# Attention keys transposed by VectorE in 32 x 32 squares, scores contracted over 32 partitions, and other issuers for residual rows and output stores

### What does this kernel compute?

```python
def _L0_xattn_ref(query, key):
    a = jnp.einsum('bqd,bkd->bqk', query, key)
    e = jax.nn.softmax(a, axis=-1)
    return jnp.einsum('bqk,bkd->bqd', e, key)
x = _layernorm(x + _L0_attn_ref(x, ...), axis=-1)         # mixer, unchanged
x = _layernorm(x + _L0_xattn_ref(x, ctx_4096), axis=-1)   # keys are the values too
x = _layernorm(x + _L0_ffn_ref(x, ...), axis=-1)
```

### Which lines change?

VectorE transposes the keys within squares of 32 x 32, so keysT holds channels in blocks of 32 partitions: block row r of 32 partitions has the keys that lay in those partitions. The scores of each block row are a product over 32 partitions, into a PSUM bank of its own, in 16 steps over the channels. ScalarE copies the transposed queries once for each block row, and evacuates x2 and two thirds of the transposed probabilities. The keys arrive in a ring of six units, each a third of a pair. Residual rows go from SBUF to SBUF, and they and the output stores are begun by GpSimd; the sync engine begins keys alone in the loop. Below is the core of the diff; routines that lose only their loop form, and the old ones, are left out.

```diff
--- before.py
+++ after.py
+KR, KB = 3, 4
+RING = 6
+UNIT = KB * DM
+SQ, NB = 32, 16
+LOWEST = -3.0e38
...
-        keys = sb("keys", [P, 2, 2, KJ, DM], f32, att)
-        keysT = sb("keysT", [P, 2, 2, KEYS], f32, att)
+        ring_a = sb("ring_a", [P, KR, 2, UNIT], f32, att)
+        keysT = sb("keysT", [P, 2, NB, KJ, SQ], f32, att)
         x1p = sb("x1p", [P, 2, DM], f32, att)
-        qT = sb("qT", [P, KT, P], f32, att)
-        probs = sb("probs", [P, KEYS], f32, att)
+        qT = sb("qT", [P, KT, 4, P], f32, att)
+        ring_b = sb("ring_b", [P, RING - KR, 2, UNIT], f32, att)
+        probs = sb("probs", [P, KJ, P], f32, att)
         probsT = sb("probsT", [P, KJ, P], f32, att)
         x2 = sb("x2", [P, 2, DM], f32, att)
...
-        scores = bank[:, 0:3, 0:KEYS // 3]
-        kt_bank = [bank[:, 3, :], bank[:, 4, :]]
+        scores = bank[:, 0:4, 0:KJ * SQ]
+        turn = bank[:, 4, :]
...
+            def load_unit(unit):
+                u, r = unit // KR, unit % KR
+                src = A["context"][2 * u:2 * u + 2, :, r * UNIT:(r + 1) * UNIT]
+                for lo, hi in ((0, 112), (112, KP)):
+                    sp.dma_start(piece(unit)[lo:hi], src[:, lo:hi, :].rearrange("q p n -> p q n")
+                                 ).then_inc(unit_loaded[slot_of(unit)], 16)
+                if unit < RING:
+                    sp.dma_start(piece(unit)[KP:P], src[:, 0:P - KP, :].rearrange("q p n -> p q n")
+                                 ).then_inc(unit_loaded[slot_of(unit)], 16)
+            load_unit(0)
+            load_unit(1)
+            load_unit(2)
+            for unit in range(KR, RING):
+                load_unit(unit)
+            for u in range(PAIRS):
+                if 1 <= u < PAIRS - 1:
+                    for r in range(KR):
+                        sp.wait_ge(s["v_mm"], KR * (u - 1) + r + 1)
+                        load_unit(KR * (u + 1) + r)
...
+            pool.wait_ge(s["p_done"], GROUPS * CT)
+            pool.wait_ge(s["m_hi_done"], GROUPS * CT)
+            pool.wait_ge(s["hd_done"], 2 * GROUPS * CT)
+            g_.memset(x1p[:].rearrange("p a d -> p (a d)"), 0.0).then_inc(s["x1p_zero"], 1)
+            def load_x1(u):
+                at_least(pool, s["z2_done"], u - 1)
+                at_least(pool, s["q_tr"], u - 1)
+                lo, hi = 2 * LEN * u, 2 * LEN * (u + 1)
+                pool.wait_ge(s["x1_set"], (hi - 1) // P + 1)
+                for q in range(2):
+                    at, end = lo + LEN * q, lo + LEN * (q + 1)
+                    row = PAD * q
+                    while at < end:
+                        n = min(end, (at // P + 1) * P) - at
+                        g_.dma_start(x1p[row:row + n, u % 2, :], acc[at % P:at % P + n, at // P, :]
+                                     ).then_inc(x1_loaded[u % 2], 16)
+                        at, row = at + n, row + n
+            def store(u):
+                pool.wait_ge(s["out_ready"], u + 1)
+                for q in range(2):
+                    g_.dma_start(A["out"][(2 * u + q) * LEN:(2 * u + q + 1) * LEN, :],
+                                 z3[PAD * q:PAD * q + LEN, u % 2, :]).then_inc(stored[u % 2], 16)
+            pool.wait_ge(s["x1p_zero"], 1)
             for t in range(TT):
+                if t in (2, 3):
+                    load_x1(t - 2)
...
+            for u in range(PAIRS + 1):
+                if u >= 1:
+                    rstd2(u - 1)
+                if 1 <= u < PAIRS - 1:
+                    load_x1(u + 1)
+                if u >= 2:
+                    rstd3(u - 2)
+                    store(u - 2)
+            rstd3(PAIRS - 1)
+            store(PAIRS - 1)
+            for i in range(2):
+                pool.wait_ge(stored[i], 32 * PAIRS // 2)
...
+            def queries(u, blocks):
+                act.wait_ge(s["q_tr"], u + 1)
+                at_least(act, s["s_mm"], 2 * u)
+                if u == 0:
+                    act.wait_ge(s["p_done"], GROUPS * CT)
+                    act.wait_ge(s["m_hi_done"], GROUPS * CT)
+                    act.wait_ge(s["hd_done"], 2 * GROUPS * CT)
+                src = turn.rearrange("p (k t) -> p k t", k=KT)
+                for c in blocks:
+                    for row in range(4):
+                        last = a(qT[SQ * row:SQ * (row + 1), :, c, :], src[SQ * c:SQ * (c + 1)], ACT.Copy)
+                if 3 in blocks:
+                    last.then_inc(s["q_set"], 1)
...
+            def x2_evac(u):
+                act.wait_ge(s["x2_tr"], u + 1)
+                a(x2T[:], misc.rearrange("p (k t) -> p k t", k=KT), ACT.Copy).then_inc(s["x2_evac"], 1)
+            def probs_exp(u):
+                act.wait_ge(s["nmax_done"], u + 1)
+                at_least(act, s["pT_tr"], KR * u)
+                at_least(act, s["z2_done"], u)
+                a(probs[:].rearrange("p j (a i) -> p a j i", i=SQ), scores.rearrange("p a (j i) -> p a j i", i=SQ),
+                  ACT.Exp, bias=S["nmax"], accum_out=S["esum"]).then_inc(s["exps_done"], 1)
+            def probs_evac(u, r):
+                act.wait_ge(s["pT_tr"], KR * u + r + 1)
+                at_least(act, s["v_mm"], KR * (u - 1) + r + 1)
+                a(probsT[:, KB * r:KB * (r + 1), :], bank[:, r, :].rearrange("p (j t) -> p j t", j=KB),
+                  ACT.Copy).then_inc(s["pT_evac12"], 1)
+            for t in range(TT):
+                if t == 4:
+                    queries(0, range(4))
+            for u in range(PAIRS):
+                if u >= 1:
+                    x2_evac(u - 1)
+                probs_exp(u)
+                if u >= 1:
+                    router_exp(u - 1)
+                if u + 1 < PAIRS:
+                    queries(u + 1, (0, 1))
+                probs_evac(u, 1)
+                probs_evac(u, 2)
+                if u + 1 < PAIRS:
+                    queries(u + 1, (2, 3))
+            x2_evac(PAIRS - 1)
+            router_exp(PAIRS - 1)
...
+            def keys_part(u, r, half):
+
+                wait_unit(dve, KR * u + r)
+                at_least(dve, s["s_mm"], 2 * (u - 1) + half + 1)
+                for q in range(2):
+                    v.transpose(
+                        keysT[:, q, 8 * half:8 * half + 8, KB * r:KB * (r + 1), :].rearrange("p b j i -> p j b i"),
+                        piece(KR * u + r)[:, q, :].rearrange("p (j h b i) -> p h j b i", j=KB, h=2, i=SQ)[:, half]
+                    ).then_inc(s["kT_set"], 1)
...
+                    if not live and st == 1:
+                        v.memset(bank[:, 3, 0:KJ * SQ].rearrange("p (j i) -> p j i", i=SQ)[:, :, KP - 3 * SQ:SQ],
+                                 LOWEST).then_inc(s["lowest_set"], 1)
+                        keys_part(0, 0, 0)
+                        keys_part(0, 0, 1)
...
+            for r in range(1, KR):
+                for half in range(2):
+                    keys_part(0, r, half)
...
+            def probs_evac(u):
+                dve.wait_ge(s["pT_tr"], KR * u + 1)
+                at_least(dve, s["v_mm"], KR * (u - 1) + 1)
+                v.tensor_copy(probsT[:, 0:KB, :], bank[:, 0, :].rearrange("p (j t) -> p j t", j=KB)
+                              ).then_inc(s["pT_evac0"], 1)
...
+            for u in range(PAIRS + 1):
+                following = 1 <= u + 1 < PAIRS
+                if u >= 1:
+                    norm2_stats(u - 1)
+                if u >= 2:
+                    norm3_sum(u - 2)
+                if u >= 1:
+                    norm2_apply(u - 1)
+                if u >= 2:
+                    norm3_stats(u - 2)
+                    norm3_apply(u - 2)
+                if following:
+                    keys_part(u + 1, 0, 0)
+                if u < PAIRS:
+                    score_max(u)
+                if u >= 1:
+                    route_logits(u - 1)
+                if following:
+                    keys_part(u + 1, 0, 1)
+                if u < PAIRS:
+                    probs_evac(u)
+                if u >= 1:
+                    route(u - 1)
+                if following:
+                    keys_part(u + 1, 1, 0)
+                    keys_part(u + 1, 1, 1)
+                if u >= 1:
+                    hw_evac(u - 1)
+                if following:
+                    keys_part(u + 1, 2, 0)
+                    keys_part(u + 1, 2, 1)
+                if u < PAIRS:
+                    norm2_sum(u)
+            norm3_sum(PAIRS - 1)
+            norm3_stats(PAIRS - 1)
+            norm3_apply(PAIRS - 1)
...
+            def turn_queries(u):
+                pe.wait_ge(x1_loaded[u % 2], x1_landed(u))
+                at_least(pe, s["q_set"], u)
+                if u == 0:
+                    pe.wait_ge(s["yres_done"], GROUPS * CT)
+                for k in range(KT):
+                    last = tr(turn[:, k * P:(k + 1) * P], x1p[:, u % 2, k * P:(k + 1) * P], ident[:])
+                last.then_inc(s["q_tr"], 1)
...
+                    if t == 5 and not has_group(g):
+                        turn_queries(0)
...
```

(264 more changed lines are left out.)

186 lines of the change are left out of this document (54 added, 132 removed).

### What did one profiled run look like?

How to read it: one execution, slowest core, us unless ns; L and a number is a source line. 1 busy time by engine, 2 the same in 40 slices (tenths; PEclk the granted TensorE clock), 3 DMA queues, 4 the chain that set the end, 5 groups by cost and what they waited for, 6 DMA issues and landing times. The chain is left out here.

```text
span 1637.5 us, 23853 instructions
## 1 busy us (share of the span) xinstructions
PE 1568.4 (96%) x9596; PEld 1250.9 (76%) x9596; DVE 1045.2 (64%) x1279; ACT 722.5 (44%) x947; POOL 640.6 (39%) x395
## 2 busy tenths in 40 slices
PE   5999999999999999999999999999975999999996
PEld 4888888989898888889898988888864455554443
DVE  5785875678487847757784877577465245444544
ACT  5664635545563646355364636454531122222120
POOL 5464534535454745346364536454451000000000
PEclk9999999999999999999999999999987899999998
DMA  4421212213121222122122213122159166667600
GB/s 142 122 89 58 78 59 75 72 43 88 59 72 59 88 65 65 59 75 78 36 89 59 86 45 97 57 66 70 38 130 220 67 156 162 162 162 153 162 16 11
DMA packets 50397, 142.93 MB, mean 87 GB/s; under 512 B 9248, under 2 KB 9376, under 8 KB 48160
## 3 DMA queue, kind: packets, MB, share of 16 engines
q1 hardware_dynamic: 50288, 141.41, 31.9%
HBM read 137.03 MB, written 4.13 MB: 86 GB/s over the span
## 5 line engine op out<-in xcount | busy, mean ns | idle before, releaser
L1104 PE MATMUL bank<-h_hi,w_hi 128*128 128x448 f32 x1152 | 338.0, 375 | 3.7 <-DVE conv L753 3.7
L1104 PE MATMUL bank<-h_lo,w_hi 128*128 128x448 f32 x1152 | 327.7, 366 | 0.0
L1104 PE MATMUL bank<-h_hi,w_lo 128*128 128x448 f32 x1152 | 327.1, 365 | 0.0
L753 DVE SCALAR_TENSOR_TENSOR conv<-bank,conv_w,conv 128x880 f32<-128x880 f32 (+2 forms) x240 | 268.0, 1117 | 79.3 <-ACT conv L552 73.6
L416 POOL TENSOR_TENSOR y_lo<-yg,y_hi 128x896 fp32r<-128x896 f32 x64 | 135.9, 2123 | 348.2 <-DVE mixw L816 202.2
L1104 PEld LDWEIGHTS bank<-h_hi,w_lo 128*128 128x128 f32 x1152 | 216.7, 188 | 17.1
L1104 PEld LDWEIGHTS bank<-h_lo,w_hi 128*128 128x128 f32 x1152 | 216.7, 188 | 16.9
L1104 PEld LDWEIGHTS bank<-h_hi,w_hi 128*128 128x128 f32 x1152 | 208.1, 188 | 25.5 <-DVE conv L753 4.6
L400 POOL TENSOR_TENSOR w_lo<-w_raw,w_hi 128x512 fp32r<-128x512 f32 x144 | 195.2, 1358 | 72.7 <-ACT w_hi L518 36.4
L432 POOL TENSOR_TENSOR mixw<-decay,cbm 64x896 f32<-64x896 f32 x64 | 154.7, 2417 | 164.2 <-ACT decay L612 92.5
L794 DVE TENSOR_TENSOR hd_dt<-bank,dt_j 128x512 f32<-128x512 f32 x128 | 82.4, 686 | 177.9 <-PE bank L1134 177.8
(11 more groups left out here) (159 smaller groups left out, 2283.9 us busy)
## 6 DMA issues: line engine op xcount, KB each, us to landing
keys<-in_context SPq DMA_DIRECT2D x16, 2688.0 KB
w_raw<-in_w_in SPq DMA_DIRECT2D x144, 256.0 KB, 2.9
decay<-cs_scratch SPq DMA_DIRECT2D x128, 196.0 KB
wo_raw<-in_w_out SPq DMA_DIRECT2D x64, 256.0 KB, 2.7
keys<-in_context SPq DMA_DIRECT2D x16, 312.0 KB
acc<-in_x SPq DMA_DIRECT2D x1, 1792.0 KB, 8.5
x_scratch<-acc SPq DMA_DIRECT2D x7, 256.0 KB, 25.9
out<-z SPq DMA_DIRECT2D x16, 112.0 KB
```

What stands on the lines that cost most here:

```text
L753: v.scalar_tensor_tensor(out=dst[:, :, sh:LEN], in0=src[:, :, 0:LEN - sh], scalar=conv_w[:, bass.ds(col, 1), TAPS - 1 - sh], in1=dst[:, :, ...
L1104: last = mm(place, w[:, k * P:(k + 1) * P], x[:, k, half * HALF:(half + 1) * HALF], start=(k == 0 and i == 0), stop=(k == KT - 1 and i == 2))
```

### How fast was the old version?

| | before |
|---|---|
| median of three runs | 1634.92 us |
| profiled execution | 1639.22 us, span 1637.5 us |
| TensorE busy | 1568.4 us (96%) |
| VectorE busy | 1045.2 us (64%) |
| ScalarE busy | 722.5 us (44%) |
| GpSimd busy | 640.6 us (39%) |
| granted TensorE clock, mean | 0.982 |
| data moved | 142.93 MB, 87 GB/s on average, 36 to 220 GB/s in slices of 41 us |

### What did the forecast say?

TensorE was taken to bound attention at 43.5 us a pair; other work 17.4 plus scores 15 gave 32.4, 35 with waits. Eight pairs saving 8.5 us: 1635 - 68 = 1567, with stalls 1570 us, range 1538 to 1622.

### Faster or slower?

New time over old: 0.9529, so faster.

The changed kernel takes 1558.78 us (median of four runs, 1556.45 to 1561.02) against 1634.94 us: ratio 0.9529, 95% interval 0.9509 to 0.9549, or 76 us less. The profiled execution has a span of 1556.6 us, 80.9 us less than before.

The account below looks back on a forecast made before the run.

Parts of the forecast that it names:

- this mechanism: In attention, TensorE sets the pace at 43.5 us a pair; moving key transposes off it removes 13.7 us.
- The transposes of VectorE: In attention, 12 square transposes at 1.1 to 1.4 us, 13 to 17 us a pair; VectorE about 26 us.
- the new scores: On TensorE in attention, 256 score products over 32-partition row blocks were put at 15 us a pair.
- a bound of 12.7 us with all small tiles together: Scores on TensorE: 16 steps of 0.79 us each if all eight small tiles run together, 12.7 us in all.
- 13.9 us from weight loads at 54 ns each: Scores on TensorE: 256 weight loads of 64 columns keep 54 ns each, 13.9 us.
- That the blocks run together: Scores on TensorE: four row blocks and two sequences run at once, 0.79 us a step.
- price for blocks that do not run together: Rival for TensorE's scores: 51 us, a pair 68 us, about 1830 us; no own chance, slower overall 0.13.
- The other work of TensorE: In attention, TensorE's work besides key transposes and scores stays, 43.5 - 13.7 - 12.4 = 17.4 us a pair.
- The waits: In attention, waits lengthen a pair on TensorE from 32.4 to 35 us.
- The head and the end: The head loses waits, 14.0 us for residual rows among them; first-pair square transposes and GpSimd's stores give most back.
- the forecast's 68 us: Whole attention stage: 8 pairs each save 8.5 us, 68 us in all.

### Why was the prediction right?

The forecast was 1570 us (1538 to 1622); measured were 1558.8.

**The main cause.** The time fell because TensorE, which had almost no gap in the attention behind its first pair (2.8 us of waits from 1300 to 1610 us), got rid of the key transposes, 13.1 us of its 43.5 us a pair, while VectorE does them beside it. A pair without key traffic now takes TensorE 29.7 us. The forecast named this mechanism, and the experiments bear it out; several of its terms were mis-sized. The transposes of VectorE take 1.21 us for 1024 elements, the forecast said 1.1 to 1.4, and VectorE is busy 25 of 30 us with all its work when the key loads of pairs 2 to 7 are left out and the intervals are shortest; the forecast said 26. The Trainium skill, in Vector Engine (DVE) Microarchitecture Reference, section 3.8, says that the 32 x 32 transpose sustains one element per cycle and lane; the trace agrees in so far as 1024 elements took a little under twice the 0.69 us of a 512-element copy.

**The scores.** The forecast put the new scores at 15 us a pair, between a bound of 12.7 us with all small tiles together and 13.9 us from weight loads at 54 ns each, plus some reserve. They took 10.56 us, so this term was mis-sized by 4.4 us, and neither bound was one. 256 weight loads fit into 10.56 us, 41 ns each, so the 54 ns that the old loads took on average, over 128 partitions, are no floor for these, over 32. And the 12.7 us came from an average of 1.03 us for four old products that included the first pair, in part at a reduced clock. Where twelve of them stand together in a later pair they take 2.67 us to the next group, 0.89 us for four, which would have given 10.9 us. That the blocks run together was right. With the row blocks one after the other, the same products took 69.56 us a pair, at a granted clock of 0.50, and the kernel 2018.7 us. The forecast's price for blocks that do not run together, 51 us a pair and 1830 us, missed the clock; at the full clock it would be about 35 us, an estimate from half of 69.56. The Trainium skill, in TensorE: Matmul & The Clock Gate, Part 3, says that weight loads overlap running products only where the row group differs and gives a factor of 3.07 for four row tiles; the factor of about 3.3 found here, with the clock's factor of two taken out, is of that size.

**The other work of TensorE** was taken as 17.4 us a pair. It is 29.7 - 10.6 = 19.1. The forecast took off 13.7 us of transposes and 12.4 us of scores, averages that included the slow first pair and counted the overlap of neighbouring groups twice. Counted from start to start in a later pair of the kernel before they are 13.1 and 11.6 us, which leaves 18.8.

**The waits.** The forecast allowed 2.6 us a pair. In the six intervals with transfers they are 35.2 - 29.7 = 5.5. That is 33 us in six intervals, and two kinds of wait make up 24.5 of them: those for residual rows (12.3 us) and pauses of 1 to 3 us within the scores (12.1 us, and 1.6 us more in the first pair). With the key loads of pairs 2 to 7 left out, both were gone from these intervals and the kernel took 1523.1 us. The rest is slower work behind the waits, at a lower granted clock: 80 products after a pause of 3.2 us took 5.16 us at a granted clock of 0.66, where 80 of an undisturbed pair take about 3.3, and products of the feed-forward and router that took 29.9 and 10.1 us without the traffic took 31.7 and 12.7. The score term came out 4.4 us smaller than forecast, the other work 1.7 us larger and the waits 2.9 us larger. These cancel, and that the pair came out at 35.2 in place of 35 is luck.

**The head and the end.** The forecast said that square transposes of the first pair and GpSimd's stores give most of the head's gain back. That step failed. The first value products came 19.6 us earlier. With only the rows and stores changed, on the kernel before, they came 12.0 us earlier, as the wait for the first rows fell from 14.0 to 1.6 us; the other 7.6 us are the difference. TensorE did wait 9.6 us for the first square transposes, but it no longer had its own to do. The stores gave back only 4 us, at the very end. Against the forecast's 68 us, 8.5 for each of eight pairs, the profiled runs differ by 80.9: the seven intervals bring 63.5 in place of 59.5, mostly because the last, without traffic, takes 29.7 and not 35, and head and end together 17.4 in place of 8.5. Most of why the result lies 11 us below 1570 is thus the head.

**Neither part alone brings the gain.** With rows and stores by GpSimd alone, on the kernel before, the time was 1629.4 us, ratio 0.9949 to the kernel before, which took 1637.4 us beside it. With VectorE's transposes but the rows of pairs 2 to 7 and the stores behind the keys on the sync engine it was 1610.8 us, ratio 0.984, for the rows then kept TensorE waiting 59.9 us. Together the ratio is 0.9529. The issuer hardly counts while a pair takes 43.5 us; at 35 us the keys keep the transfer engines busy for 0.83 of the time instead of 0.66, and rows queued behind them come late. The ring of six units and the evacuations moved to ScalarE were not run alone. They had little to win by themselves, as TensorE waited only 2.8 us from 1300 to 1610 us in the kernel before.

What stays open: what TensorE's pauses within the scores are. They need the key traffic, as the run without reloads shows. Their places are set by the count of instructions and not by time: with the rows by GpSimd and with the rows by the sync engine they come after the same products, 243 of the first pair's 256 and then 176, 213, 250, 160, 197 and 235 of the next six. Between two pauses lie 250 to 253 or 377 to 378 products of all kinds, two or three times 126, and each of the six stretches of 5 or 6 us around the later pauses has one transfer of instructions, of 16 KB. That fits instructions that are fetched in blocks and arrive late behind the keys, but no run changed the fetching alone, so it is not shown.

### What carries over to other kernels?

Where TensorE has no gap, work that it does only to rearrange data can go to an engine with room, and, as here, splitting the contraction into blocks of 32 partitions need not cost time if neighbouring products alternate between the blocks. Shortening the compute raises the transfer rate that it asks for, here from 155 to 200 GB/s in a pair with key loads; small transfers that the next step needs belong on another queue than the bulk loads, and their time to land is to be read again after the change. A term of a forecast is best read from a steady stretch of the timeline: the busy times averaged over the stage took in a slow first pair here and the overlaps of groups, and were 0.6 and 0.8 us a pair too high. The last store is another matter: no keys are queued then, and here it ended 4 us sooner when the sync engine began it.

### What did the runs show of the hardware?

A busy TensorE does not by itself keep the high clock. With row blocks one after the other it was busy 15.00 of 15 us at a granted clock of 0.50 (1.2 GHz), while the interleaved order ran the same products at 1.00 (2.4 GHz).

The residual rows of a pair, 16 to 112 KB a transfer from SBUF to SBUF, landed 10.1 us after their start (median; 2.1 us at the least) when GpSimd began them, and for pair 2 about 29 us after it behind the keys on the sync engine's queue. A last store begun by GpSimd ended 4 us later after the last norm than one begun by the sync engine.

Eight tiles of 32 x 64 (four row blocks by two sequences) ran together: 256 products of up to 384 columns in fp32, weight loads included, took 10.56 us, 41 ns each.
